# Three moves in the order of work and 220 products of the identity with itself

## The chip, the cores and the metric

One core of a Trainium2 chip. The time is device microseconds of one execution of the whole program. Engines are named as in the profile: PE (TensorE, the matmuls; PEld its weight loads), DVE (VectorE), ACT (ScalarE), POOL (GpSimd), SP (SyncE, which only issues DMAs here). Each engine works through its own queue in program order, and the queues meet only at semaphores.

## What is computed

Two layers, each an attention and a routed feed-forward block. Every block is wrapped as x = x + layernorm(block(layernorm(x))), on 1024 tokens of 256 features in f32:

```python
x = x + _layernorm(_L0_attn_ref(_layernorm(x), ...))  # linear attention, 32 heads of 64
x = x + _layernorm(_L0_ffn_ref(_layernorm(x), ...))   # routed to 1 of 8 experts, plus a shared expert
x = x + _layernorm(_L1_attn_ref(_layernorm(x), ...))  # softmax attention, 32 query and 8 key heads of 8
x = x + _layernorm(_L1_ffn_ref(_layernorm(x), ...))   # routed again

# L0 attention:  q = relu(x Wq), k = relu(x Wk), v = x Wv
# kv = k^T v;  out = (q kv) / clip(q . sum(k), 1e-6);  out Wo + bo
# routed block:  e = argmax(x router_w); score = sigmoid(max)
# h = silu(xs gate_w[e]) * (xs up_w[e]) with xs = x score;  h down_w[e] + the same form with shared weights
```

## The kernel before

The 1024 tokens are eight tiles of 128 (NT = 8), four per batch (TB = 4); "half 0" and "half 1" are the two batches. x, its normalised form xn and its transpose xT stay in SBUF. One function per engine holds that engine's whole program; the order within each is written out by hand.

A block boundary runs like this. DVE makes the block's result y tile by tile with `bn_stats` behind it (`y_tiles`), and closes a half with `close_stats(1, half)`: mean and variance, then semaphore var_ready. POOL raises the variance to the power -0.5 (`pool_rstd`, L496). DVE adds the normalised y to x (`sum_x`, L649), takes the statistics of the new x (`stats_x`, L623) and closes those with `close_stats(0, half)`; POOL makes the second rstd. ACT (`normalise`, L918) or DVE (`normalise_x`, L673) writes xn, PE transposes it (`turn_x`, L1034) and ACT copies xT out of PSUM (L903). `close_x` is `sum_x` and `stats_x` in one. `stats_x` finds the sums it must wait for by counting four back from DVE's last marked instruction.

Layer 0's attention (`pe_l0`, `dve_l0`) goes through four slices of 512 channels; the order of products is the list STREAM. For each of eight q tiles of a slice, DVE scales q by the reciprocal normaliser (L800, product BC), ACT rounds it to q_hi (L958), DVE subtracts to get q_lo (`q_low`, L751), and PE uses both in OUT (L297 to L299). In the last slice the y tiles are interleaved with BC(1, i) (`first_batch`). POOL, in `pool_l0`, sums k per slice (L550 to L555), and is then free until the first `pool_rstd`.

A routed block (`pe_moe`): shared units on PE cover the routing; POOL scatters rows by expert to DRAM (L575), SP fetches them sorted (xg), and from unit 5 on PE reads the expert numbers, turns the rows (`turn_rows`, L1203), and runs gate_up (L1186 routed, L1179 shared) and down (L1215).

Layer 1's attention (`pe_l1`, `dve_l1`, `act_l1`, `pool_l1_loop`): four tiles of qkv for batch 0 (`project_qkv`, L1424; DVE adds the bias in `take`, L1572), high and low parts stacked by ACT, DVE and POOL (k_stacked, q_stacked), turns of k and q (FIRST, L1452), then a loop of 73 steps. Step c makes four score products (`scores1`, L1466, three PSUM banks in a ring) whose maxima DVE takes (L1591); six steps later the exact scores (`scores2`, L1481), ACT's exp (L1365) and the weighing by values (L1496). Batch 1's projection rides on steps 4 to 7 (QKV_AT = 4), its xn on step 3. `outputs(n)` on DVE divides head group n by its sum (n = 15 at step 72); from step 64 batch 0's output is turned and projected, and behind the loop batch 1's (`turn_att`, `project`).

Of the kernel before, what the change touches and what calls it, by code (L numbers as in the profile page):

```python
# [19 lines left out]
F32 = mybir.dt.float32  # L20
# [4 lines left out]
ALU = mybir.AluOpType  # L25
# [3 lines left out]
P = 128  # L29
B, S, D = 2, 512, 256  # L30
NT = B * S // P
TB = S // P
# [8 lines left out]
NS = INNER // SL  # L41
CH = SL // P
# [31 lines left out]
NG = B * NKV  # L74
# [3 lines left out]
def build(nc, a, out):  # L78
    ctx = ExitStack()
    with ctx:  # L80
# [448 lines left out]
        def pool_l0(pool, link, weight_lo):  # L529
            g = nc.gpsimd  # L530
            for half in range(2):
                sl = slice(half * TB, (half + 1) * TB)
                pool.wait_ge(split_hi, half + 1)
                g.tensor_tensor(xn_lo[:, sl], xn[:, sl], xn_hi[:, sl].bitcast(F32), ALU.subtract).then_inc(split_lo, 1)
                if half == 0:
                    weight_lo("q", 0)
            pool.wait_ge(split_lo, 2)
            pool.wait_ge(xT_made, 4)
            for zero in (nk[0], nk[1], rec2[0]):
                g.memset(zero[:].bitcast(F32), 0.0).then_inc(rec_zeroed, 1)  # L540
            for s in range(NS):
                for b in range(B):

                    pool.wait_ge(dve_done, dve_through(s, ("K", b, TB - 1)))
                    hi, lo = k_hi[b][:].bitcast(F32), k_lo[b][:].bitcast(F32)
                    if s:
                        pool.wait_ge(product, made(s - 1, ("S", b, 0)))
                    if s or b:
                        pool.wait_ge(ksum_ready, s * B + b)
                    link(g.tensor_tensor(ksum_t[:], hi[:, 0:2], hi[:, 2:4], ALU.add))  # L550
                    link(g.tensor_tensor(ksum[b][:], lo[:, 0], lo[:, 1], ALU.add))
                    link(g.tensor_tensor(ksum_t[:, 1], ksum_t[:, 0], ksum_t[:, 1], ALU.add))
                    link(g.tensor_tensor(ksum_t[:, 0], lo[:, 2], lo[:, 3], ALU.add))
                    link(g.tensor_tensor(ksum_t[:, 0], ksum_t[:, 0], ksum[b][:], ALU.add))
                    g.tensor_tensor(ksum[b][:], ksum_t[:, 0], ksum_t[:, 1], ALU.add).then_inc(ksum_ready, 1)  # L555
                if s + 1 < NS:
                    weight_lo("k", s + 1)
                    weight_lo("q", s + 1)

        def pool_moe(pool, l):  # L560
            g = nc.gpsimd
# [27 lines left out]
        def vector_program(dve):  # L589
            v = nc.vector  # L590
            count = [0]
# [43 lines left out]
            def y_tiles(p, tiles, make_y):  # L635
# [3 lines left out]
                for t in tiles:  # L639
                    dve.wait_ge(y_ready, p * NT + t + 1)  # L640
                    tile_stats(y, t)

            def sum_x(p, half):

                dve.wait_ge(rstd_ready[1], 2 * (2 * p + half) + 1)
                if p:
                    dve.wait_ge(x_summed, (p - 1) * NT + (half + 1) * TB)
                for t in range(half * TB, (half + 1) * TB):
                    ins = v.scalar_tensor_tensor(x[:, t, :], y[:, t, :], rstd[1][:, t:t + 1], x[:, t, :],  # L649
                                                 ALU.mult, ALU.add)  # L650
                    if p == BLOCKS - 1:
                        ins.then_inc(last_summed, 1)
                    else:
                        mark(ins)

            def stats_x(half):

                first = count[0] - TB
                for i in range(TB):
                    dve.wait_ge(dve_chain, first + i + 1)  # L660
                    tile_stats(x, half * TB + i)
                close_stats(0, half)

# [64 lines left out]
            close_x(1, 0)  # L728
            y_tiles(1, range(6, 8), moe_y)
            close_stats(1, 1)  # L730
            sum_x(1, 1)
            l1_y = dve_l1(dve, link, mark, settle, y_tiles, close_stats, stats_x, close_x)
            normalise_x(3, 0)
            for t in range(TB, NT):
                y_tiles(2, (t,), l1_y)
# [10 lines left out]
        def dve_l0(dve, link, mark, settle, first_batch):  # L746
# [6 lines left out]
            for s, n in BY_DVE:  # L753
# [46 lines left out]
                    ins = v.tensor_tensor(q[b][:, i], q[b][:, i], pt[:], ALU.mult)  # L800
                ins.then_inc(dve_done, 1)
                if kind == "BC":
                    if i:
                        q_low(s, b, i - 1)
                    if i == CH - 1:
                        q_low(s, b, i)
                    if (s, b) == (NS - 1, 1):
                        first_batch(i)
# [211 lines left out]
        def tensor_program(pe):  # L1020
            mm = nc.tensor.matmul

            def turn_x(p, parts):

                if p == 0:
                    pe.wait_ge(consts, 4)
                for i in parts:
                    bank_no = TURN_X[p][i]
                    if bank_no in TURN_X[p][:i]:
                        pe.wait_ge(xT_ready, 4 * p + TURN_X[p].index(bank_no) + 1)  # L1030
                    for t in (2 * i, 2 * i + 1):
                        pe.wait_ge(xn_ready[t // TB], TB * p + t % TB + 1)
                        for c in range(KC):
                            last = nc.tensor.transpose(ps[bank_no][:, c * 256 + t % 2 * P:c * 256 + (t % 2 + 1) * P],  # L1034
                                                       xn[:, t, c * P:(c + 1) * P], ident[:])
                    last.then_inc(xT_made, 1)

            pe_l0(pe, turn_x)
            pe_moe(pe, 0, turn_x)
            pe_l1(pe, turn_x)  # L1040
            pe_moe(pe, 1, turn_x)

        def pe_l0(pe, turn_x):
            mm = nc.tensor.matmul
# [89 lines left out]
        def pe_moe(pe, l, turn_x):  # L1134
# [97 lines left out]
            for i in range(3, NU + 2):  # L1232
                if i < NU:
                    gate_up(i)
                if i <= NU:
                    turn_h(i - 1)
                for r in rows_at_unit(i):
                    if r == 0:
                        pe.wait_ge(expert_ready[l], 1)
                    experts[r] = pe.value_load(expert[0:1, r:r + 1], min_val=0, max_val=E - 1)  # L1240
                    turn_rows(r)
                down(i - 2)
# [171 lines left out]
        def pe_l1(pe, turn_x):  # L1414
# [114 lines left out]
            turn_x(2, range(2))  # L1529
            for t in range(TB):  # L1530
                project_qkv(t)
            for what in FIRST:
                turn(what)
            for c in range(END):
                d = c - LAG
                if c == 3:
                    turn_x(2, range(2, 4))
                if c < STEPS:
                    scores1(c, 0)
                if 0 <= d < STEPS:  # L1540
                    scores2(d, 0)
                if 0 <= d - 2 < STEPS and (d - 2) % TB:
                    weigh(d - 2, 0)
                for what in turns_at(c):
                    turn(what)
                if c < STEPS:
                    scores1(c, 1)
                if 0 <= d < STEPS:
                    scores2(d, 1)
                if QKV_AT <= c < QKV_AT + TB:  # L1550
# [6 lines left out]
                    turn_att(c - PROJ_AT)  # L1557
                if 1 <= c - PROJ_AT <= TB:
                    project(c - PROJ_AT - 1)
            for t in range(TB, NT):  # L1560
                turn_att(t)
            for t in range(TB, NT):
                project(t)

        def dve_l1(dve, link, mark, settle, y_tiles, close_stats, stats_x, close_x):
            v = nc.vector
            dve.wait_ge(l1_ordered, L1_ORDERED)
            dve.wait_ge(l1_consts, L1_CONSTS)
# [11 lines left out]
                if t:  # L1580
                    key_lo(t - 1)
            key_lo(TB - 1)
            stats_x(1)

            def maximum(c, j):

# [25 lines left out]
            for c in range(END):  # L1612
# [13 lines left out]
                if c == PROJ_AT + TB:  # L1626
                    close_stats(1, 0)
                if c == PROJ_AT + TB + 1:
                    close_x(2, 0)
            return l1_y  # L1630

        @block.sync
# [42 lines left out]
```

## Time and profile before

| | |
|---|---|
| median of 3 runs | 704.34 us (702.82 to 704.74) |
| the profiled execution | 704.51 us, span 702.8 us |
| PE busy | 606.2 us (86%), 4164 instructions |
| DVE busy | 403.2 us (57%) |
| ACT busy | 322.6 us (46%) |
| POOL busy | 201.4 us (29%) |

Times in the trace are microseconds from the start of the span. Layer 0's attention ends near 250, its routed block near 343, layer 1's attention runs from there to 594 and the last routed block to 684. The page lists busy time, the span in 40 slices of 17.57 us, and the chain of work that ended last; the timeline and the windows show a stretch in detail. A matmul's duration includes its way through the array, so the pace of a run of matmuls is read from starts, or from the chain.

### The profile page before, as it was taken

To read this page: it belongs to the slowest core of one execution; us is meant where nothing else is said; L and a number is where in the kernel's file an instruction comes from. 1 tells how busy PE (TensorE), PEld (TensorE's weight loads), DVE (VectorE), ACT (ScalarE), POOL (GpSimd) and SP (SyncE) were. 2 spreads that over 40 slices of the span, in tenths; PEclk is the share of its full clock that TensorE was granted. 3 is DMA by queue.
4 is the path that set the end of the run, shared out by engine and by line. 5 is a ranking of instruction groups with operands and counts; after the bars stand their busy time and mean duration, and the time that the engine had idled before them with its cause. 6 is when DMAs were issued, how large, how long until landed. Compare 5 with 4: busy or idle time off the path is not lost.

```text
span 702.8 us, 11372 instructions
## 1 busy us (share of the span) xinstructions
PE 606.2 (86%) x4164; PEld 396.1 (56%) x4164; DVE 403.2 (57%) x921; ACT 322.6 (46%) x637; POOL 201.4 (29%) x301
## 2 busy tenths in 40 slices
PE   3999999999999977699546999999999998759990
PEld 2878988887887743466323444444444445436650
DVE  4427525705724884133365789989899936613335
ACT  4523423523422341133232588898888873213321
POOL 5870731561360023323322031210101002131331
PEclk9999999999999999799865799999999999979995
DMA  6001100200590056223300000000000000931213
GB/s 209 31 1 54 68 1 31 90 1 31 142 144 33 1 170 231 80 68 117 110 26 0 0 2 1 1 2 1 2 2 1 1 2 21 337 122 38 79 50 120
DMA packets 40775, 42.58 MB, mean 61 GB/s; under 512 B 7633, under 2 KB 36177, under 8 KB 40721
## 3 DMA queue, kind: packets, MB, share of 16 engines
q1 hardware_dynamic: 38512, 35.81, 17.6%
q0 software_dynamic: 2208, 6.05, 2.2%
q8 instruction: 35, 0.57, 0.4%
q14 instruction: 20, 0.16, 0.1%
HBM read 30.78 MB, written 11.06 MB: 60 GB/s over the span
## 4 chain that ended last, share of the span: by engine, by line
PE 75%; DVE 9%; ACT 6%; DMA 4%; POOL 3%; issue 2%; SPq 0%; ACTq 0%; POOLq 0%; DVEq 0%
PE psum L1466 9%; PE psum L297 8%; PE psum L1496 8%; PE psum L299 8%; PE psum L298 8%; PE psum L1186 8%; PE psum L1215 5%; PE psum L1452 4%; ACT pr L1365 3%; DVE stat L623 2%; PE psum L1424 2%; POOL sorted_x L575 2%; PE psum L1126 2%; PE psum L1179 1%; PE psum L1034 1%
## 5 line engine op out<-in xcount | busy, mean ns | idle before, releaser
L1591 DVE TENSOR_REDUCE mx<-psum 128x1 f32<-128x512 f32 x256 | 158.8, 681 | 23.9 <-PE psum L1466 23.1
L1365 ACT ACTIVATE pr<-psum 128x512 f32<-128x512 f32 x256 | 138.9, 599 | 27.8 <-PE psum L1481 27.2
L1466 PE MATMUL psum<-kT,qT 32*128 32x512 f32 x256 | 81.4, 519 | 3.4 <-DVE mx L1591 2.7
L1496 PE MATMUL psum<-pr,vals 128*32 128x256 f32 x1024 | 77.6, 389 | 0.0
L1481 PE MATMUL psum<-qT,kT 32*128 32x512 f32 x256 | 66.1, 492 | 0.2 <-DVE qkv L1572 0.2
L1466 PEld LDWEIGHTS psum<-kT,qT 32*128 32x128 f32 x256 | 35.2, 190 | 50.4 <-issue 23.8
L1186 PE MATMUL psum<-w_gu,xgT 128*128 x120 | 59.1, 616 | 0.0
L581 POOL DMA_INDIRECT routed_y<-yr,xg x30 | 28.7, 958 | 87.2 <-DVE yr L831 87.2
L496 POOL TENSOR_TENSOR rstd<-var,mhalf 128x4 f32<-128x4 f32 x16 | 16.4, 1028 | 115.9 <-DVE nmean L633 115.9
L1406 POOL CAST mp<-mx 128x16 bf16<-128x16 f32 x16 | 3.1, 196 | 157.0 <-DVE mx L1591 157.0
L822 DVE SCALAR_TENSOR_TENSOR h<-psum,xg,sg 128x256 f32<-128x256 f32 x30 | 14.5, 484 | 52.4 <-ACT sg L984 52.4
L984 ACT ACTIVATE sg<-psum,xg 128x256 f32<-128x256 f32 x30 | 14.2, 473 | 64.8 <-PE psum L1186 64.8
L952 ACT ACTIVATE q<-psum 128x512 f32<-128x512 f32 x32 | 19.1, 596 | 48.8 <-PE psum L299 48.8
L297 PE MATMUL psum<-kvo_hi,q_hi 128*128 128x256 f32 x128 | 37.7, 295 | 2.8 <-DVE q_lo L751 2.8
L958 ACT ACTIVATE q_hi<-q 128x512 fp32r<-128x512 f32 x32 | 20.2, 632 | 41.3 <-DVE q L800 41.3
L1496 PEld LDWEIGHTS psum<-pr,vals 128*32 128x32 f32 x1024 | 22.2, 108 | 29.7 <-ACT pr L1365 18.3
L550 POOL TENSOR_TENSOR ksum_t<-k_hi 128x1024 f32<-128x1024 f32 x8 | 19.2, 2404 | 64.3 <-DVE k_lo L769 64.1
L1034 PE MATMUL psum<-ident,xn_id 128*128 128x128 f32 x64 | 13.4, 366 | 27.7 <-ACT xn_id L918 26.7
L299 PE MATMUL psum<-kvo_hi,q_lo 128*128 128x256 f32 x128 | 36.2, 283 | 0.0
L298 PE MATMUL psum<-kvo_lo,q_hi 128*128 128x256 f32 x128 | 36.1, 282 | 0.0
L1186 PEld LDWEIGHTS psum<-w_gu,xgT 128*128 128x128 f32 x120 | 24.0, 200 | 17.3 <-issue 15.5
L774 DVE TENSOR_TENSOR nk<-psum,same_head 128x8 f32<-128x8 f32 x16 | 1.9, 162 | 53.1 <-PE psum L1104 53.1
(206 smaller groups left out, 1366.7 us busy)
## 6 DMA issues: line engine op xcount, KB each, us to landing
w_gu<-in_L_ffn_gate_w SPq DMA_DIRECT2D x16, 256.0 KB, 5.0
w_gu<-in_L_ffn_up_w SPq DMA_DIRECT2D x16, 256.0 KB, 5.1
w_d<-in_L_ffn_down_w SPq DMA_DIRECT2D x16, 256.0 KB, 5.1
xg<-sorted_x SPq DMA_DIRECT2D x30, 129.0 KB, 2.3
sorted_x<-zeros SPq DMA_DIRECT2D x30, 128.0 KB, 4.5
wk_f<-in_L_attn_Wk SPq DMA_DIRECT2D x4, 512.0 KB, 5.2
wq_f<-in_L_attn_Wq SPq DMA_DIRECT2D x4, 512.0 KB, 5.9
wv_f<-in_L_attn_Wv SPq DMA_DIRECT2D x4, 512.0 KB, 3.7
```

The source lines that it names most:

```text
L297: nc.tensor.matmul(o, lhs[0], rhs[0], start=start, stop=False, **kw)
L298: nc.tensor.matmul(o, lhs[0], rhs[1], start=False, stop=False, **kw)
L299: return nc.tensor.matmul(o, lhs[1], rhs[0], start=False, stop=stop, **kw)
L581: g.indirect_dma_start(routed_y[l][:, :], bass.IndirectOffsetOnAxis(ap=xg[r % NXG][:, D:D + 1].bitcast(U32), axis=0), yr[r % 4][:], None). ...
L1186: last = mm(ps[2 + u % 2][:], xgT[r % 2][:, c], w_gu[:, bass.ds(experts[r], 1), c, :], start=(c == 0), stop=(c == KC - 1))
L1215: last = mm(ps[6 + u % 2][:, 0:D], hT[u % 2][:, c], w, start=(c == 0), stop=(c == FC - 1))
L1365: nc.scalar.activation(pr[d % 3][:, j], s2_bank(d, j), ACT.Exp, scale=SCALE).then_inc(exp_ready, 1)
L1452: last = nc.tensor.transpose(into[:, t * P:(t + 1) * P], src, ident[:])
L1466: mm(s1_bank(c, j), qT1[n % 2][rows, t * P:(t + 1) * P], kT[n // GH][rows, :], start=True, stop=True).then_inc(s1_made, 1)
L1481: mm(s2_bank(d, j), kT[n // GH][rows, kc * P:(kc + 1) * P], qT2[n % 2][rows, :], start=True, stop=True).then_inc(s2_made, 1)
L1496: last = mm(ps[AV_BANK][j * VW:(j + 1) * VW, cols], vals[:, n // NKV * TB + kc, n % NKV // GH * GH + j, :], pr[d % 3][:, j, cols], start=( ...
L1591: v.tensor_reduce(mx[n % 2][:, t, j:j + 1], s1_bank(c, j), AX.X, ALU.max, negate=True).then_inc(max_read, 1)
```

## The change

Three moves. First, in layer 0's last slice the eight q_lo subtractions go from DVE to POOL, behind POOL's sums of k and ahead of its first rstd. Second, at the boundary into layer 1's attention, the statistics of x's half 1 (`stats_x(1)`) are taken directly behind its sum, ahead of the four takes, and no longer behind them. Third, at the loop's end the statistics of half 0 are taken behind the loop, and only the sum stays at step 69. `stats_x` now remembers for each half where its sums stand (`sums_from`).

And a function `keep_warm(n, bank)`: n products of the 128x128 identity with itself, into a PSUM bank that nobody reads before it is written again. It stands on PE's queue: 14 at the end of layer 0's attention; 40 in each routed block behind expert_ready; 30 behind the first y tile of layer 0's routed block and 8 behind the variance of x's half 0; 4 behind each of four takes and 6 behind each of four q_stacked; 4 behind each half of the scores in the loop's steps 0 to 3; 6 ahead of the last turn of oT; 10 behind the loop.

```diff
--- before.py
+++ after.py
@@ -556,6 +556,11 @@
                 if s + 1 < NS:
                     weight_lo("k", s + 1)
                     weight_lo("q", s + 1)
+            for b in range(B):
+                for j in range(CH):
+                    pool.wait_ge(q_hi_ready, ((NS - 1) * B + b) * CH + j + 1)
+                    g.tensor_tensor(q_lo[b][:, j], q[b][:, j], q_hi[b][:, j].bitcast(F32),
+                                    ALU.subtract).then_inc(q_lo_ready, 1)
 
         def pool_moe(pool, l):
             g = nc.gpsimd
@@ -640,8 +645,11 @@
                     dve.wait_ge(y_ready, p * NT + t + 1)
                     tile_stats(y, t)
 
+            sums_from = [0, 0]
+
             def sum_x(p, half):
 
+                sums_from[half] = count[0]
                 dve.wait_ge(rstd_ready[1], 2 * (2 * p + half) + 1)
                 if p:
                     dve.wait_ge(x_summed, (p - 1) * NT + (half + 1) * TB)
@@ -655,9 +663,8 @@
 
             def stats_x(half):
 
-                first = count[0] - TB
                 for i in range(TB):
-                    dve.wait_ge(dve_chain, first + i + 1)
+                    dve.wait_ge(dve_chain, sums_from[half] + i + 1)
                     tile_stats(x, half * TB + i)
                 close_stats(0, half)
 
@@ -728,8 +735,9 @@
             close_x(1, 0)
             y_tiles(1, range(6, 8), moe_y)
             close_stats(1, 1)
-            sum_x(1, 1)
-            l1_y = dve_l1(dve, link, mark, settle, y_tiles, close_stats, stats_x, close_x)
+            close_x(1, 1)
+            l1_y = dve_l1(dve, link, mark, settle, y_tiles, close_stats, sum_x)
+            stats_x(0)
             normalise_x(3, 0)
             for t in range(TB, NT):
                 y_tiles(2, (t,), l1_y)
@@ -800,9 +808,9 @@
                     ins = v.tensor_tensor(q[b][:, i], q[b][:, i], pt[:], ALU.mult)
                 ins.then_inc(dve_done, 1)
                 if kind == "BC":
-                    if i:
+                    if i and s + 1 < NS:
                         q_low(s, b, i - 1)
-                    if i == CH - 1:
+                    if i == CH - 1 and s + 1 < NS:
                         q_low(s, b, i)
                     if (s, b) == (NS - 1, 1):
                         first_batch(i)
@@ -1036,9 +1044,19 @@
                     last.then_inc(xT_made, 1)
 
             pe_l0(pe, turn_x)
+            keep_warm(14, 0)
             pe_moe(pe, 0, turn_x)
+            pe.wait_ge(y_ready, NT + 1)
+            keep_warm(30, 2)
+            pe.wait_ge(var_ready[0], 10)
+            keep_warm(8, 2)
             pe_l1(pe, turn_x)
             pe_moe(pe, 1, turn_x)
+
+        def keep_warm(n, bank_no):
+
+            for _ in range(n):
+                nc.tensor.matmul(ps[bank_no][:, 0:P], ident[:], ident[:], start=True, stop=True)
 
         def pe_l0(pe, turn_x):
             mm = nc.tensor.matmul
@@ -1237,6 +1255,7 @@
                 for r in rows_at_unit(i):
                     if r == 0:
                         pe.wait_ge(expert_ready[l], 1)
+                        keep_warm(40, 0)
                     experts[r] = pe.value_load(expert[0:1, r:r + 1], min_val=0, max_val=E - 1)
                     turn_rows(r)
                 down(i - 2)
@@ -1529,22 +1548,34 @@
             turn_x(2, range(2))
             for t in range(TB):
                 project_qkv(t)
-            for what in FIRST:
-                turn(what)
+            for t in range(TB):
+                pe.wait_ge(qkv_ready, t + 1)
+                keep_warm(4, 3)
+            turn(FIRST[0])
+            for t in range(TB):
+                pe.wait_ge(q_stacked[0], t + 1)
+                keep_warm(6, 3)
+            turn(FIRST[1])
             for c in range(END):
                 d = c - LAG
                 if c == 3:
                     turn_x(2, range(2, 4))
                 if c < STEPS:
                     scores1(c, 0)
+                if c < QKV_AT:
+                    keep_warm(4, 3)
                 if 0 <= d < STEPS:
                     scores2(d, 0)
                 if 0 <= d - 2 < STEPS and (d - 2) % TB:
                     weigh(d - 2, 0)
                 for what in turns_at(c):
+                    if what == ("o", NG - 1):
+                        keep_warm(6, 3)
                     turn(what)
                 if c < STEPS:
                     scores1(c, 1)
+                if c < QKV_AT:
+                    keep_warm(4, 3)
                 if 0 <= d < STEPS:
                     scores2(d, 1)
                 if QKV_AT <= c < QKV_AT + TB:
@@ -1557,12 +1588,13 @@
                     turn_att(c - PROJ_AT)
                 if 1 <= c - PROJ_AT <= TB:
                     project(c - PROJ_AT - 1)
+            keep_warm(10, 3)
             for t in range(TB, NT):
                 turn_att(t)
             for t in range(TB, NT):
                 project(t)
 
-        def dve_l1(dve, link, mark, settle, y_tiles, close_stats, stats_x, close_x):
+        def dve_l1(dve, link, mark, settle, y_tiles, close_stats, sum_x):
             v = nc.vector
             dve.wait_ge(l1_ordered, L1_ORDERED)
             dve.wait_ge(l1_consts, L1_CONSTS)
@@ -1580,7 +1612,6 @@
                 if t:
                     key_lo(t - 1)
             key_lo(TB - 1)
-            stats_x(1)
 
             def maximum(c, j):
 
@@ -1626,7 +1657,7 @@
                 if c == PROJ_AT + TB:
                     close_stats(1, 0)
                 if c == PROJ_AT + TB + 1:
-                    close_x(2, 0)
+                    sum_x(2, 0)
             return l1_y
 
         @block.sync
```

## Rows read from the trace of the kernel before

**Rows 1.** The page, part 2: clock granted to TensorE, in tenths, 40 slices

```profile
PEclk9999999999999999799865799999999999979995
```

**Rows 2.** Windows: length, busy PE, PEld, DVE, ACT, POOL; granted clock, DMA, GB/s

```profile
281.00:282.00 1.00, 0.00 (x0) 0.00 (x0) 0.00 (x0) 0.00 (x0) 0.69 (x2) 0.89 0.32 112
...
385.00:386.00 1.00, 1.00 (x6) 1.00 (x6) 0.90 (x2) 0.34 (x1) 0.00 (x0) 0.50 0.00 0
```

**Rows 3.** Chain in order of time: start, us, engine, tile, line, count

```profile
210.94 0.89 PE psum L1104 x8
...
262.03 0.87 PE psum L1034 x8
```

**Rows 4.** Chain, end of layer 0's attention

```profile
245.88 0.60 DVE q L800
...
247.16 0.69 DVE q_lo L751
247.85 1.59 DVE x L649 x4
```

**Rows 5.** Groups by line and shape: busy us, mean ns; idle before

```profile
L496 POOL TENSOR_TENSOR rstd<-var,mhalf 128x4 f32<-128x4 f32 x16 | 16.4, 1028 | 115.9 <-DVE nmean L633 115.9
...
L555 POOL TENSOR_TENSOR ksum<-ksum_t 128x512 f32<-128x512 f32 x8 | 10.3, 1290 | 0.6
```

**Rows 6.** Timeline, PE and DVE, start of MoE 0: start, us, engine, line

```profile
253.66 2.08 PE L1034 MATMUL psum<-ident,xn_id 128*128 128x128 f32 x8 [3.34 <-ACT xn_id L918]
...
262.26 0.42 DVE L820 TENSOR_TENSOR h<-sg,psum 128x256 f32<-128x256 f32 x1
```

**Rows 7.** Waits: waiter, what ended it; total us, times, longest

```profile
PE psum L1203 <- DMA xg<-sorted_x: 15.7, 2, 8.0
```

**Rows 8.** Chain, first routed rows of MoE 0 and MoE 1

```profile
286.75 1.34 PE psum L1203 x4
...
289.80 2.89 PE psum L1186 x4
...
293.99 1.72 PE psum L1186 x4
...
627.53 1.36 PE psum L1203 x4
...
630.60 3.15 PE psum L1186 x4
```

**Rows 9.** Chain, from MoE 0 to the attention of layer 1

```profile
348.18 0.76 DVE y L892 x2
...
360.91 6.70 PE psum L1424 x16
...
375.09 1.10 PE psum L1452 x4
```

**Rows 10.** Timeline, DVE, first take and first maxima

```profile
363.77 0.56 DVE L1572 TENSOR_TENSOR qkv<-psum,bqkv 128x384 f32<-128x384 f32 x1 [2.28 <-PE psum L1424]
...
377.69 6.07 DVE L1591 TENSOR_REDUCE mx<-psum 128x1 f32<-128x512 f32 x10 [6.89 <-PE psum L1466]
```

**Rows 11.** Chain, the loop's first steps

```profile
376.86 0.84 PE psum L1466 x3
...
395.93 1.50 PE psum L1424 x4
...
399.15 0.43 PE psum L1466 x2
```

**Rows 12.** Timeline, PE, last turn of oT

```profile
585.86 0.63 PE L1452 MATMUL psum<-ident,oT 128*128 128x128 f32 x4 [0.81 <-ACT oT L1355]
```

**Rows 13.** Chain, loop end

```profile
585.60 1.33 DVE stat L623 x4
...
587.79 0.30 DVE xn_id L1599
...
594.90 0.44 DVE stat L623
```

## Prediction

> **What bounds the kernel now.** I read the page's line of granted clock first: it is full except in slices 16 and 35 (the middle of the two MoE layers), in 19 to 22 (from MoE 0 into the attention loop of layer 1) and in the last [rows 1]. Then the chain of the last end in order of time: between the stage boundaries it is PE, piece after piece; at each boundary it is a serial chain of DVE, POOL and ACT while PE waits, and after each wait PE works at half clock. So the kernel is bound by PE, by the boundary chains, and by the cold PE behind them. The windows show when: the clock, 1.00 for 2.4 GHz and 0.50 for 1.2, falls 3.1 us after PE stops (278.7 to 281.8), and in the loop's first steps it stays at 0.50 with PE busy for the whole microsecond [rows 2]. The sum is made stretch by stretch along the chain.
>
> **Price of a product.** A product of two 128x128 f32 operands appears as two instructions; L1104 makes four of them, eight instructions, in 0.89 us [rows 3]: 0.223 us each at full clock, 0.446 at half. A transpose is one instruction, eight in 0.87 us [rows 3]: 0.11 each. All 14 + 38 + 40 + 32 + 16 + 2 x 40 = 220 added products are thus about 49 us of PE at full clock; what counts is how much of that lies in waits.
>
> **End of layer 0.** The last slice's eight q_lo subtractions move from DVE to POOL. On DVE one costs 0.69 us and the last stands directly ahead of sum_x: the q update ends at 246.47, sum_x starts at 247.85 [rows 4]. Removing them brings that q update forward to about 245.2 (two q_lo of 0.61 on the path, less waiting for PE). But POOL's own rstd for that half is queued behind all eight moved subtractions. A POOL operation of 128x512 takes 1.29 us and rstd 1.03 [rows 5]. So from the q update's end: ACT's q_hi 0.7 (to 247.16), POOL q_lo 1.3, rstd 1.03, queue steps 0.15, in all 3.1 instead of 1.38 us; sum_x starts near 248.2, 0.35 late. Bounds: 0 (q_lo at DVE's 0.69) to 0.7 late. The 14 products (3.1 us) lie in PE's wait of 3.34 us, 250.3 to 253.7 [rows 6], which now begins some 1.7 us earlier; they should keep the clock for the router products. That gain goes again: DVE normalises the second half and then makes h(1), 262.26 to 262.68 [rows 6], and PE's next transposes wait for that h as before. PE, whose transposes ended at 262.03 + 0.87 [rows 3], was about 0.2 us later there than DVE allows, and gives that back. Sum: **+0.1 us** (-0.5 to +0.7).
>
> **Wait for the sorted rows, both MoE layers.** PE waits twice for xg, 8.0 and 7.7 us [rows 7]. expert_ready is long given, so the 40 products start at once, at full clock: 8.9 us, an overshoot of 0.9 and 1.2 us. Layer 0: rows turned from 287.65 instead of 286.75. Then at full clock four transposes 0.44, down(3) 0.86 (half of gate_up's columns), first routed gate_up 1.72 as the second took: end at 290.67. Before it ended at 289.80 + 2.89 = 292.69 [rows 8]. **-2.0 us.** Layer 1: 628.77 + 3.02 = 631.79 against 630.60 + 3.15 = 633.75 [rows 8]: **-1.95 us.** From there both run at PE's pace of about 3 us a unit, so the gain stays. Each lies between -1.4 (0.6 us more overshoot) and -2.9 (none).
>
> **From MoE 0 to attention.** The 30 products wait for the first y tile, 348.18 + 0.4 [rows 9], and start at half clock. How soon does it rise? Both MoE rows tell: gate_up of 1.72 us took 2.89 and 3.15, so 2.34 and 2.86 of those were cold and the clock rose 5.4 and 5.9 us after PE began. With 5.3: 12 cold products and 18 warm end at 358.0, after var_ready; 8 more end at 359.8. The transposes, xT's copy and the four project_qkv follow. A project at full clock is 384 columns, three quarters of gate_up's 1.72 = 1.29 us. So PE reaches the end of project_qkv at 359.8 + 0.44 + 0.14 + 0.57 + 0.04 + 5.16 = 366.2, where it was 360.91 + 6.70 = 367.6 [rows 9].
> The second repair moves the statistics of x's second half (2.05 us of DVE) ahead of the four takes. There they are covered: DVE had been idle for 2.28 us until 363.77 [rows 10]. take(0) comes after them at 363.4, and the last take waits for PE anyway. POOL's rstd, which stood ahead of the four q_lo of attention, then runs at 363.5, and the q_lo, one per take, end near 368.6. Alone, this would bring the turn of q1 from 375.09 [rows 9] to about 368.6.
> But PE has 16 products after the takes and 24 after the q_stacked waits, all in its own queue ahead of that turn, and nearly every semaphore is given before PE gets there. So: 366.2 + 40 x 0.223 + two turns of 0.44 + copy of q1 0.60 + 0.1 = 376.7 against 376.86 for the first score product [rows 11]. The repair's 6 us are spent on the products. **-0.2 us**; bounds: +1.0 if the clock rises later or the project is cold, -1.5 if the 30 and 8 end in time and products cost less.
>
> **The loop's first four steps.** Before, the first score product to the end of project_qkv(5) is 376.86 to 397.43, 20.6 us [rows 11], most of it at half clock [rows 1]. New, at full clock: a step is four score products of 0.215 [rows 11] and eight added of 0.223, 2.64 us of PE; DVE's maxima need 4 x 0.61 = 2.44 (ten in 6.07 [rows 10]). So PE sets the pace: 4 x 2.64 + turn of q1 0.6 + turn_x 0.95 = 12.1. Step 4 adds 1.4 (its last two wait for DVE's bank), project 1.3; step 5: 0.45 + 0.6 + 0.65 + 1.3. End after 17.8 us: **-2.8 us**. Bounds: -4.3 if DVE's 24 maxima and two takes set it (16.3), -1.2 if steps wait for both engines in turn.
>
> **Loop end.** The third repair takes x's statistics (585.60 to 587.60, [rows 13]) out of the way of outputs(15). But the six products before its turn start when PE ends the last weighing at 585.05 and end at 586.4, where oT had let it go at 585.86 [rows 12]. outputs(15) ends at 587.65 instead of 588.09 [rows 13]. Then the moved statistics (2.0), POOL's rstd (1.03 [rows 5] + 0.1) and normalise_x (1.35) come in series on DVE, to 592.15, where before the rstd ran beside outputs(15). Four y tiles at 0.87 (an add and a stat of 0.44 each) follow: 595.6, against 594.90 + 0.44 = 595.34 [rows 13]. The ten products (2.2 us, start of turn_att at 589.3 instead of 588.14) keep the clock for the projections but are no longer late: DVE is. **+0.25 us** (-0.6 to +0.8).
>
> **Sum.** 0.1 - 2.0 - 0.2 - 2.8 + 0.25 - 1.95 = -6.6 us. The profiled execution took 704.51 us (span 702.8 and 1.7 around it); the median of the runs is 704.34, 0.17 less. 704.5 - 6.6 = 697.9; against the median 697.8. I say **697.9**. With all terms at one end it would be 692 or 703; independent as they are, 694.5 to 701.
>
> **Rivals.**
> *Slower: identity products do not count as work for the clock.* Then each block runs cold after its first 3.1 us and PE's queue is simply longer. MoE waits: 14 products warm, 26 at 0.446, 14.8 us in place of 8, +6.7 and +6.9. The 38 cold products last 17 us from 348.6, +6.8. The 40 after project_qkv: +8 beyond. Loop: a step is 4 x 0.43 + 8 x 0.446 = 5.3, +10.5 for four. About +39: 744 us. It decides as soon as more than about a fifth of the products are cold. For it: in the trace PE was busy with 32-row scores and transposes at 0.50 in the loop's first steps [rows 1, 2], so being busy is not enough. Against: these are plain full 128x128 products, and in the trace plain full products (project_qkv, gate_up) are what ran when the clock rose. The Trainium skill's page TensorE: Matmul & The Clock Gate, section Part 4: PE-mode transpose, states that transposes by the identity do not engage the full clock; by that rule, taken over to products of the identity, this rival's result would hold. The half-clock microsecond full of transposes agrees with it for transposes; no row shows identity products. Chance 0.06.
> *Slower in the loop alone:* the 32-row scores pull the clock down in spite of eight products a step. Four steps of 5.3 us and cold turns make some 31 us of the 17.8, +13: 711 us. Against: in the later loop, with about 2 us of weighing in a step of 2.85, the clock stayed at full. 0.04.
> *Faster: a product of the identity is one instruction of 0.11 us,* as transposes are. Then nothing overshoots: -0.9 and -1.2 at xg, -4.4 before q1's turn, -1.5 in the loop: 690. Against: every f32 product of the trace that is not a transpose has two. 0.04.
> *No change:* overshoots take back what the clock gives (each wait 1 us shorter than read, first steps bound by both engines): 702.5 to 705. 0.04.
>
> **How the numbers follow.** Forecast 0.82, rivals 0.06, 0.04, 0.04, 0.04. About 0.3% (2.1 us) is what a measurement here can tell from no change. Faster 0.82 + 0.04 = 0.86, same 0.04, slower 0.10. The range: the forecast's 694.5 to 701, widened to 693 to 702 for the bounds of the terms; the slow rivals and the 690 are left out, together with edges about 0.2.
>
> **What would show it.** Granted clock 1.00 through both xg waits and first routed gate_up at 1.72; L1203's first transposes about 0.9 us after xg landed; a block of 24 products just ahead of q1's turn, with q1 not before 375; loop steps of about 2.7 to 3 us at clock 1.00; sum_x of layer 0 waiting for POOL's rstd; DVE waiting for rstd ahead of normalise_x at the loop's end. Wrong: a clock of 0.50 while identity products run, products at 0.11, or q1's turn much earlier than 375.

## The result, and the profile after

The changed kernel takes 701.21 us (median; 699.5 to 702.36) where the kernel before takes 703.2 us in the same comparison (702.18 to 704.74): ratio 0.9972, 95% interval 0.9964 to 0.9979. That is 2.0 us less; 6.6 us were forecast, so the direction held and more than two thirds of the gain is missing.

The profiled execution after took 700.17 us (span 698.4), 1.0 below its median; that of before lay 1.3 above. Of the 4.4 us between the spans, 1.97 are there before the first changed instruction has run: ACT's last copy of kx ends layer 0's third of the work at 227.54 before and at 225.57 after. So every stage below is counted from that copy, in both kernels.

The page's line of granted clock after, 40 slices, against [rows 1]:

```profile
PEclk9999999999999999999899999999999999999996
```

The dips in slices 16, 20 to 22 and 35 are gone; slice 19 keeps its 8. The line hides short falls: the windows show 0.50 from 599.6 to 602.8 after, and from 255.0 to 257.5 and 589.2 to 592.2 before, where its slices read 9. The prediction, which took it for full outside the dips, missed those two falls. PE is busy for 639.8 us (92%), 33.6 us more than before; the added products alone are 55.2 us of it. By the prediction's stages:

| end of stage | before | after | term measured | term predicted |
|---|---|---|---|---|
| last copy of kx | 227.54 | 225.57 | | |
| end of layer 0, to POOL's first scatter | 272.86 | 271.32 | +0.43 | +0.1 |
| wait for sorted rows, MoE 0, to its first y tile | 348.18 | 344.72 | -1.92 | -2.0 |
| to attention, first score | 376.86 | 373.41 | 0.0 | -0.2 |
| loop's first steps, end of project_qkv(5) | 397.43 | 393.37 | -0.6 | -2.8 |
| loop end, to x's last sums | 597.20 | 593.18 | 0.0 | +0.25 |
| start of MoE 1, router logits (no step of mine) | 606.22 | 603.68 | **+1.5** | 0 |
| wait for sorted rows, MoE 1, end of first routed gate_up | 633.75 | 629.31 | -1.9 | -1.95 |

Two lines carry the miss: the loop's first steps (2.2 us short) and a stretch that the prediction does not have at all.

The chain of the changed kernel in order of time (start, us, engine, tile, line, pieces; L1059 is a product of the identity, two instructions each), for [rows 3, 4, 8, 9, 11, 13]:

```profile
244.05 1.27 POOL q_lo L562
245.32 0.99 POOL rstd L496
...
246.33 1.70 DVE x L657 x4
...
277.18 8.93 PE psum L1059 x80
...
287.42 1.72 PE psum L1204 x4
...
345.19 11.18 PE psum L1059 x76
...
357.50 5.43 PE psum L1443 x16
362.92 3.57 PE psum L1059 x32
366.49 0.44 PE psum L1471 x4
366.93 5.36 PE psum L1059 x48
372.29 0.45 PE psum L1471 x4
...
373.92 1.09 PE psum L1059 x8
375.01 0.43 PE psum L1485 x2
375.44 1.09 PE psum L1059 x8
...
388.63 1.49 PE psum L1443 x4
...
391.87 1.50 PE psum L1443 x4
...
585.73 1.02 POOL rstd L496
...
586.78 1.38 DVE xn_id L680 x4
...
617.32 8.93 PE psum L1059 x80
...
627.60 1.72 PE psum L1204 x4
```

Read from the top: POOL's rstd stands directly behind its moved q_lo; 80 instructions of 40 products take 8.93 us (0.223 each) and the routed gate_up behind them 1.72; 38 products take 11.18; 16 and 24 products fill PE from 362.92 to 372.29, around the turn of k (366.49), with q1's turn behind; and each block of four products in the loop costs 1.09 us where four cost 0.89.

The timeline after (start, us, engine, line, operation; in brackets the idle time before and who ended it):

```profile
364.46 0.73 POOL L1342 TENSOR_TENSOR qs<-qkv,qs 128x256 f32<-128x256 f32 x1 [0.56 <-ACT qs L1336]
...
375.47 1.29 DVE L1622 TENSOR_REDUCE mx<-psum 128x1 f32<-128x512 f32 x2 [0.23 <-PE psum L1485]
...
592.21 3.70 PE L1197 MATMUL psum<-shared_gu,xT 128*128 128x512 f32 x8
597.27 0.44 PE L1213 MATMUL psum<-ident,h 128*128 128x128 f32 x2 [1.36 <-DVE h L828]
598.63 1.57 PE L1042 MATMUL psum<-ident,xn_id 128*128 128x128 f32 x8 [0.93 <-DVE xn_id L680]
```

POOL ends the last q_stacked at 365.2, and q1's turn comes 7 us later. In the loop DVE waits 0.23 us ahead of each pair of maxima [rows 10]: PE sets the pace, as forecast, but at 3.02 us a step. At the start of MoE 1 PE waits 1.36 us for h and, after 0.44 us of work, 0.93 us for xn. Before, the first of these waits was 0.59 us:

```profile
601.29 0.44 PE L1195 MATMUL psum<-ident,h 128*128 128x128 f32 x2 [0.59 <-DVE h L820]
```

The windows after say what follows (length; PE, PEld, DVE, ACT, POOL; clock, DMA, GB/s), the transposes of 1.57 us among it (1.32 before):

```profile
598.00:599.00 1.00, 0.36 (x3) 0.34 (x4) 0.93 (x3) 0.12 (x1) 0.46 (x3) 1.00 1.09 368
...
600.00:601.00 1.00, 1.00 (x5) 0.91 (x5) 0.00 (x0) 0.76 (x2) 0.00 (x0) 0.50 1.09 381
```

### The profile page after: what moved, and what is told of

Its sections match the earlier page's. It is cut to its first block, busy times and chain, and to the rows that moved or that the text cites. A ratio compares the mean times of both kernels' runs of the same rounds, so it can differ in the third digit from the quotient of the medians.

```text
span 698.4 us, 12252 instructions
## 1 busy us (share of the span) xinstructions
PE 639.8 (92%) x4604; PEld 439.5 (63%) x4604; DVE 398.6 (57%) x913; ACT 322.1 (46%) x637; POOL 212.0 (30%) x309
## 4 chain that ended last, share of the span: by engine, by line
PE 81%; DVE 8%; ACT 6%; DMA 2%; POOL 2%; issue 1%; ACTq 0%; POOLq 0%; SPq 0%; DVEq 0%
PE psum L1515 9%; PE psum L297 8%; PE psum L1485 8%; PE psum L299 8%; PE psum L298 8%; PE psum L1204 7%; PE psum L1059 7%; PE psum L1233 5%; PE psum L1471 4%; ACT pr L1384 3%; PE psum L1197 2%; DVE stat L628 2%; PE psum L1144 2%; PE psum L1443 2%; PE psum L1213 1%
## 5 line engine op out<-in xcount | busy, mean ns | idle before, releaser
L1485 PE MATMUL psum<-kT,qT 32*128 32x512 f32 x256 | 76.6, 494 | 2.3 <-DVE mx L1622 1.6
L1485 PEld LDWEIGHTS psum<-kT,qT 32*128 32x128 f32 x256 | 32.9, 182 | 45.3 <-issue 22.1
L1059 PE MATMUL psum<-ident 128*128 128x128 f32 x440 | 55.2, 286 | 5.3 <-DVE y L900 5.3
L1059 PEld LDWEIGHTS psum<-ident 128*128 128x128 f32 x440 | 52.9, 200 | 8.3 <-DVE y L900 5.7
L1204 PE MATMUL psum<-w_gu,xgT 128*128 x120 | 56.4, 593 | 0.0
```

Source lines behind the costliest of these rows:

```text
L1059: nc.tensor.matmul(ps[bank_no][:, 0:P], ident[:], ident[:], start=True, stop=True)
L1204: last = mm(ps[2 + u % 2][:], xgT[r % 2][:, c], w_gu[:, bass.ds(experts[r], 1), c, :], start=(c == 0), stop=(c == KC - 1))
L1485: mm(s1_bank(c, j), qT1[n % 2][rows, t * P:(t + 1) * P], kT[n // GH][rows, :], start=True, stop=True).then_inc(s1_made, 1)
```

## The experiments

Each kernel is the changed one with the edit shown, unless it says otherwise. Medians stand beside those of the kernel before from the same comparison (702.55 to 703.62), and kernels of different comparisons are set against each other by their ratios. What a stage gained is read from the profiles, counted from the last copy of kx as above; a negative number is time gained on the kernel before:

| gain up to (us) | first scatter | first y of MoE 0 | first maxima | last y of attention | logits of MoE 1 |
|---|---|---|---|---|---|
| the change | +0.43 | -1.49 | -1.77 | -2.04 | -0.57 |
| order_only | +0.44 | -0.07 | -5.26 | -5.53 | -3.90 |
| products_only | -0.12 | -1.75 | -0.43 | -1.53 | -1.53 |
| no_entry | +0.43 | -1.39 | -7.72 | -6.15 | -6.17 |
| entry_cover | +0.46 | -1.64 | -8.21 | -8.46 | -6.86 |
| fill_moe1 | +0.43 | -1.68 | -1.55 | -1.89 | -1.91 |
| last_qlo_dve | -1.23 | -3.18 | -3.69 | -3.94 | -2.60 |
| no_third | +0.46 | -1.38 | -1.14 | -2.17 | -2.16 |
| best | -1.25 | -2.89 | -10.12 | -10.40 | -10.41 |
| best_no_third | -1.25 | -3.10 | -10.34 | -11.41 | -11.41 |

### The two halves of the change alone

order_only: `keep_warm` issues nothing; the waits around it stay.

```diff
-            for _ in range(n):
+            for _ in range(0):
```

> The three moves alone, no products. Theory (each product block costs its place in PE's queue; the moves have a worth of their own): against the kernel before, +0.4 us at the end of layer 0, 0 at both waits for sorted rows, -5.5 us at the turn of q1 (the q_stacked of attention end near 365.5 of the changed kernel's trace, where the turn came at 372.3 behind 40 products), 0 in the loop's first steps (half clock as before, some 20 us from the first score to the end of project_qkv(5)), -0.3 at the loop's end: 703.2 - 5.4 = 697.8 us, faster than the changed kernel by 3.4. Rival (the gain of the changed kernel is that of the products, the moves bring nothing): 703 us.

Measured: 701.3 us, ratio 0.9976 (0.9962 to 0.999), 1.6 us less than before. Neither number was met. The moves do bring q1's turn forward (its copy comes 5.3 us sooner). The 0.4 us lost at layer 0's end are made up by the first y of MoE 0, but 1.6 go at the start of MoE 1. The profiled execution still shows 4.3 us at its end and lies 2.0 us below its median; why the median keeps only 1.6 stays open. Its four executions below 700 us have a mean granted clock of 0.943 to 0.945 and the other eight 0.938 to 0.941, but no trace shows where the clock falls in those.

products_only: the order of before, with all 220 products where the change has them and none of its three moves.

> The order of before with all 220 products of the change, none of its three moves. Theory: moves and products spend the same wait ahead of q1's turn, so the products alone bring nearly what both bring: 2.0 and 1.9 us at the two waits for sorted rows, 0.7 in the loop, some 0.3 ahead of it, less up to 1.5 at the start of layer 1's routed block and 0.4 at the loop's end: 699.5 us. Rival: the two add; both give 2.0 and the moves alone 1.6, so that the products alone give 0.4: 702.2.

Measured: 699.54 us, ratio 0.9946 (0.9932 to 0.996), 4.1 us less. So the products alone bring 4.1, the moves alone 1.6, and both together 2.0: **the moves make the kernel with the products slower** (the intervals of products_only and of the change do not meet). The timeline of PE in products_only shows the place at which they contend:

```profile
368.44 5.62 PE L1051 MATMUL psum<-ident 128*128 128x128 f32 x48 [1.35 <-POOL qs L1334]
373.90 0.60 PE L1463 MATMUL psum<-ident,qs 128*128 128x128 f32 x4
```

Even here, where POOL ends its last q_stacked only at 370.4, the 24 products run as one block and hold q1's turn until 373.9.

### The products ahead of q1's turn

no_entry takes the 16 and 24 products out and leaves their waits; entry_cover puts nine there without waits:

```diff
-            for t in range(TB):
-                pe.wait_ge(qkv_ready, t + 1)
-                keep_warm(4, 3)
+            keep_warm(6, 3)
             turn(FIRST[0])
-            for t in range(TB):
-                pe.wait_ge(q_stacked[0], t + 1)
-                keep_warm(6, 3)
+            keep_warm(3, 3)
             turn(FIRST[1])
```

> The changed kernel without the 16 and 24 products between project_qkv and the turn of q1. Theory: the turn of q1 follows the last q_stacked, 365.3 instead of 372.3, 7.0 us earlier; the clock is still up there (PE waits only some 2 us) and the loop's products hold it: 701.2 - 7.0 = 694.2 us. Rival (the 40 products are what keeps the clock for the loop): the first score products run at half clock and the loop's products with them, some 5 us lost again: 699 us.

Measured: 694.89 us, ratio 0.9892 (0.9873 to 0.991).

> The changed kernel with 6 products behind project_qkv and 3 behind the turn of k in place of 16 and 24, both without a wait ahead of them. Theory (products are free as long as they end before the wait does, and 9 fit between the end of project_qkv and the last q_stacked): the turn of q1 comes as early as without products, about 7 us ahead of the changed kernel, and at full clock; the loop's first two blocks take 1.09 us instead of 2.00 and 1.78: 692 us. Rival (the clock falls all the same): 694.9 us as without the 40.

Measured: 694.02 us, ratio 0.9876 (0.9858 to 0.9893). Chain of no_entry:

```profile
366.30 0.74 POOL qs L1342
...
367.38 1.10 PE psum L1471 x4
...
369.95 2.00 PE psum L1059 x8
```

and of entry_cover:

```profile
364.23 1.34 PE psum L1059 x12
...
366.87 0.45 PE psum L1471 x4
...
368.49 1.09 PE psum L1059 x8
```

Taking the 40 products out frees some 6 us, as the theory said: the second move was worth that all along, and the products had spent it. Without any cover PE idles there, q1's turn takes 1.10 us and the loop starts at half clock (2.00 us a block); nine products keep turn (0.45) and blocks (1.09) at full clock. The profile of entry_cover gains 2.3 us at the last y of attention over no_entry, of which 1.6 goes again at the start of MoE 1, so that the medians differ by less than their intervals. entry_cover fell short of its 692 by that.

### The loop's first steps

no_loop leaves out the 32 products of steps 0 to 3, loop_four keeps one block of four a step (behind `scores1(c, 1)`), and loop_eight makes it one block of eight:

```diff
-                if c < QKV_AT:
-                    keep_warm(4, 3)
...
                 if c < QKV_AT:
-                    keep_warm(4, 3)
+                    keep_warm(8, 3)
```

> The changed kernel without the 32 products in the loop's first four steps. In the changed kernel a block of four took 1.09 us there instead of 0.89 and the time from the first score product to the end of project_qkv(5) was 19.9 us. Theory (the products are dear and the clock, up through the 40 products just ahead, lasts for a part of the steps): 17 to 18.5 us, 701.2 - 2.2 = 699.0 us. Rival (without them the clock falls at once): 20.6 us as before, 701.9 us.

Measured: 700.92 us, ratio 0.9977 (0.9967 to 0.9988): the 32 products are worth nothing that can be measured. Windows of no_loop:

```profile
376.00:378.00 2.00, 1.59 (x5) 0.56 (x4) 2.00 (x5) 0.00 (x0) 0.00 (x0) 1.00 0.00 0
378.00:380.00 2.00, 2.00 (x6) 1.19 (x6) 2.00 (x4) 0.00 (x0) 0.00 (x0) 0.52 0.00 0
```

Without them DVE's maxima set the pace (busy 2.00 of the 2 us from 376, PE 1.59), and the clock does fall, at 378; from the first maxima to take(5) it is 19.8 us against 19.4 with them. What the clock gives, the products take.

> The changed kernel with one block of four products in each of the loop's first four steps instead of two. Theory (a block costs 1.09 us between score products, and four products a step still hold the clock): PE's step is 0.86 + 1.09 = 1.95 us, under DVE's 2.44, so DVE sets the pace; first score product to the end of project_qkv(5) 17 us instead of 19.9: 698.4 us. Rival (four a step don't hold the clock): it falls in the second step and the stretch takes some 20 us: 701.3 us.

Measured: 702.68 us, ratio 1.0016 (0.9993 to 1.004). A miss: the clock fell twice in the stretch,

```profile
380.00:382.00 2.00, 2.00 (x9) 1.42 (x8) 0.78 (x2) 0.00 (x0) 0.00 (x0) 0.50 0.00 0
390.00:392.00 2.00, 2.00 (x4) 1.18 (x4) 1.33 (x3) 0.00 (x0) 0.20 (x1) 0.50 0.00 0
```

so that it paid for products and for cold scores both.

> The changed kernel with the eight products of each of the loop's first four steps in one block. Theory (the 0.2 us over 4 x 0.223 is a price of each change between score products and products): a block of eight takes 1.98 us instead of 2 x 1.09, 0.8 us less over four steps: 700.4 us. Rival (each product costs 0.27 us there, whatever stands beside it): the block takes 2.18 us and nothing changes: 701.2 us.

Measured: 702.8 us, ratio 0.9998 (0.9987 to 1.001). A miss in the other way. Chain of loop_eight:

```profile
376.00 1.98 PE psum L1059 x16
377.98 0.47 PE psum L1485 x2
378.45 0.69 DVE mx L1620
...
379.18 0.49 PE psum L1485
379.67 1.98 PE psum L1059 x16
```

The block itself is as expected, 8 x 0.223 + 0.2 = 1.98. But a step takes 3.67 us: the third bank of the ring is free only when DVE has taken a maximum, so scores, a maximum and the block follow one another instead of running side by side.

best_loop_two is the version best (below) with blocks of two.

> The same with blocks of two products, not four, behind each half of the scores in the loop's steps 0 to 3. Theory: a block costs 0.2 us beyond its products, so 0.65 instead of 1.09; a step is then 2 x (0.43 + 0.65) = 2.16 us of PE and DVE's four maxima of 0.61 set the pace, about 2.5 instead of 3.0 us a step: 2.0 us less, 688.8. Rival: with half the products the clock falls in the scores, as with one block of four per step: project_qkv(4) at 2.86 us instead of 1.5, and the time 1 to 2 us above that of four per block, 692.

Measured: median 691.45 us, ratio 0.9814 (0.9773 to 0.9855, without the longest execution). Three executions took 687.79 to 689.16 us at a mean granted clock of 0.985 to 0.986, and three 693.74 to 699.69 at 0.966 to 0.974: both theories are seen, in different executions. Its chain, in the profiled one, starts as the first has it and its windows go on as the second:

```profile
366.26 0.64 PE psum L1061 x4
366.90 0.64 PE psum L1491 x2
```

```profile
366.00:368.00 2.00, 2.00 (x12) 1.40 (x10) 1.70 (x3) 1.67 (x4) 0.00 (x0) 1.00 0.00 0
368.00:370.00 2.00, 2.00 (x10) 1.33 (x8) 1.98 (x4) 0.00 (x0) 0.00 (x0) 0.72 0.03 8
370.00:372.00 2.00, 2.00 (x8) 1.21 (x6) 1.29 (x2) 0.00 (x0) 0.00 (x0) 0.50 0.00 0
```

Two, four and eight products cost 0.64, 1.09 and 1.98 us: 0.22 each, and 0.2 for the block. With blocks of two the clock holds only sometimes.

### The start of MoE 1

fill_moe1 puts products into the two waits.

```diff
+            if l:
+                keep_warm(6, 0)
             turn_h(0)
+            if l:
+                keep_warm(4, 0)
```

> The changed kernel with 6 products ahead of the first turn of h and 4 ahead of the turns of xn's half 1 in the second routed block, where PE waited 1.36 and 0.93 us and the clock then fell. Theory (the clock that fell there cost 1.5 us): clock 1.00 from 597 to 604, down(0) 0.86 instead of 1.71 and logits 1.03 instead of 1.32, 701.2 - 1.4 = 699.8 us. Rival (the half clock there is hidden behind DVE): 701.2 us.

Measured: 699.45 us, ratio 0.996 (0.9944 to 0.9975). That interval still meets the change's; the profile decides: the clock stays at 1.00, and the loss of 1.5 us between the last y of attention and the logits is gone (-1.89 to -1.91). So the clock was the cause of that loss. no_third asks what made the wait long enough:

```diff
-            l1_y = dve_l1(dve, link, mark, settle, y_tiles, close_stats, sum_x)
-            stats_x(0)
+            l1_y = dve_l1(dve, link, mark, settle, y_tiles, close_stats, close_x)
...
-                    sum_x(2, 0)
+                    close_x(2, 0)
```

> After the change without its third move: the statistics of x's half 0 stand at step 69 again, ahead of outputs(15). Theory: with PE warm the loop's end is set by PE (turn of oT, ten products, turns, projection), and the moved statistics, rstd and normalise_x make DVE's y tiles 0.8 us late; undone, the last y tile comes 3.7 us after the projection's start instead of 4.5, PE waits 0.6 us for h instead of 1.4 in the routed block behind it, and its clock stays up there (1.5 us): 701.2 - 0.8 - 1.5 = 698.9. Rival: the clock falls there whatever the order at the loop's end, because PE is there sooner in the warm kernel; then 700.4 or more.

Measured: 698.77 us, ratio 0.9947 (0.9931 to 0.9963). Its timeline of PE, and its windows:

```profile
598.85 0.44 PE L1212 MATMUL psum<-ident,h 128*128 128x128 f32 x2 [0.59 <-DVE h L827]
600.22 1.32 PE L1041 MATMUL psum<-ident,xn_id 128*128 128x128 f32 x8 [0.93 <-DVE xn_id L680]
```

```profile
600.00:602.00 2.00, 1.78 (x12) 1.36 (x13) 1.37 (x5) 1.02 (x2) 0.12 (x1) 1.00 1.05 361
```

The wait for h is 0.59 us instead of 1.36, the clock stays at 1.00, and the loss is 0.0. By the ratios the kernel is 1.8 us faster than the change. From the first maxima to the last y of attention the kernel gains 1.0 where the change gains 0.3. **In the profiles the third move costs the warm kernel 0.8 us at the loop's end and 1.5 behind it.** The table bears it out: the three rows that lack the move (products_only, no_third, best_no_third) gain 1.0 to 1.1 over that stretch (those that have it some 0.3, and no_entry, whose loop starts at half clock, loses 1.6), and lose nothing at the start of MoE 1. Those that have it and no fill lose 1.3 to 1.6 there, with one exception: no_entry waited 1.35 and 0.93 us, too, and kept its clock in its profile.

### The end of layer 0

last_qlo_dve gives the last of the eight subtractions back to DVE.

```diff
-                for j in range(CH):
+                for j in range(CH - b):
...
-                    if i == CH - 1 and s + 1 < NS:
+                    if i == CH - 1 and (s + 1 < NS or b == B - 1):
+                        if s + 1 == NS:
+                            dve.wait_ge(q_lo_ready, NS * B * CH - 1)
                         q_low(s, b, i)
```

> The changed kernel with the very last of the eight moved q_lo subtractions back on DVE. Theory (the first move gains nothing because POOL's rstd stands behind the last q_lo): DVE makes it in 0.7 us, POOL's rstd is long done, and sum_x starts 1.5 us earlier, and with it the rest: 699.7 us. Rival (DVE's chain there hides it, or PE's turns are late anyway): 701.2 us.

Measured: 698.07 us, ratio 0.9934 (0.9917 to 0.9951). Its chain:

```profile
244.15 0.64 ACT q_hi L968
...
244.88 0.69 DVE q_lo L759
245.57 1.58 DVE x L657 x4
```

x's sum follows q_lo at once, the rstd being ready; the scatter comes 1.7 us sooner than after the change, and 1.2 sooner than before. The median gained more than the 1.5 us expected; four of the six executions had a higher granted clock than the profiled one (last section).

### All repairs together

best joins entry_cover, fill_moe1 and last_qlo_dve; best_no_third also undoes the third move.

> After the change with three repairs at once: nine uncoupled products in place of 16 and 24 ahead of q1's turn, ten products in the start of layer 1's routed block, and the last q_lo back on DVE. Theory: the three losses lie in different stretches of one chain and add: 694.0 us (the nine products alone) less 1.6 (the routed block's start) less 1.6 (the end of layer 0) = 690.8, between 689.5 and 691.5. Rival: part of it is waited away again further on, as the moves' gain was: 692.5 or more.

Measured: 690.31 us, ratio 0.9814 (0.9799 to 0.9829), 13.3 us less than before: the three losses add, as the first theory had it.

> The version with the three repairs (690.3 us) without the third move. Theory: there the ten products in the routed block hold the clock already, so only the 0.8 us of the late y tiles come back: 689.5. Rival: the third move pays once the clock is held, since DVE's statistics are out of the way of outputs(15): 691.

Measured: 689.73 us, ratio 0.9821 (0.9804 to 0.9838). In the profile it is 1.0 us ahead at the last y of attention (-11.41 against -10.40), but the intervals overlap: with the clock held, the runs do not tell the two apart.

## Why the prediction was only partly right

**Price of a product.** Held: 0.223 us, two instructions, 440 in all. The rival of 0.11 us is out.

**The clock.** Held: the 38 products took 11.18 us, which is what a rise of the clock some 5.3 us after their start gives (the windows grant 0.50 from 345 to 350 and 1.00 from 351); all at half clock they would take 17. The slow rival, at 744 us, was that identity products do not count. The Trainium skill's page TensorE: Matmul & The Clock Gate, section Part 4: PE-mode transpose, has that for transposes by the identity; carried over to products of the identity it does not hold, as the 11.18 us show. No run here has transposes by themselves. The other slow rival, in the loop alone, did not come either, though one argument against it was weak: the weighing of the later loop is 1.2 us of a step (8.34 of the 20 us from 450), where the prediction had about 2.

**End of layer 0.** The mechanism held (POOL's rstd behind the moved q_lo, sum_x 0.5 late, 0.35 forecast). The quarter of a microsecond that PE was to give back behind it did not come: +0.4 in place of +0.1, inside its bounds. That the 14 products kept the clock there is in part luck: no_entry, no_third, loop_four and loop_eight run the same program up to there, and in their profiles it fell all the same (0.50 from 255 to 257 in loop_eight and no_third).

**Waits for the sorted rows.** Both held: -1.9 and -1.9 for -2.0 and -1.95.

**MoE 0 to attention.** Held, and shown by taking the products out: the second move's 6 us were there and were spent on the 16 and 24 products. What was forecast here was a loss in plain sight: nine products in place of 40 give 6.7 us by the ratios.

**The loop's first four steps: the term that was mis-sized.** Forecast were 17.8 us from the first score to the end of project_qkv(5), for a step of 2.64 us of PE; it took 19.96, for a step of 3.02. Each of the eight blocks cost 1.09 us and not 0.89, which is 1.6 us, and the two projections between scores 1.49 and 1.50 and not 1.29, which is 0.4: together 2.0 of the 2.2. The price stood in my own rows: 395.93 in [rows 11] is a projection between scores at 1.50 us. I had priced it at three quarters of gate_up, from a place where nothing but full products surround it, and the blocks in the same way from L1104 [rows 3].

**Loop end.** On its face the term held (0.0 for +0.25, inside its bounds), and for the reason given: DVE's statistics, POOL's rstd and normalise_x come in series (585.73 and 586.78 in the chain above). But it was read against before, and not against the same kernel without the move, where the end comes 0.8 us sooner.

**The step that was missing.** I followed DVE's lateness up to the last y tile and stopped. PE now ends the shared gate_up at 595.9, ahead of DVE; its wait for h grows from 0.59 us to 1.36. Between 595.9 and 599.4 PE is busy for 1.21 us, with nothing but turns of h and xn; then the clock falls, and 1.5 us of the routed block's start go, for which the prediction had no term. The prediction asked of every wait that it filled how long PE stands; it did not ask it again of the waits that the change lengthens.

In sum: 2.2 us of the loop, 1.5 at the start of MoE 1, 0.3 at layer 0's end, 0.2 ahead of the loop and 0.1 at the two waits for rows, less 0.2 by which the loop's end came out better, make 4.1; the terms measured in the stage table come to -2.5, 4.1 short of the 6.6.

## What to carry to other kernels

Fill a wait with less work than it holds, and price the filler behind its real neighbours: a block among 32-row scores costs 0.2 us more than the same block among full products, and forty products ahead of a turn cost the whole gain of the move that had brought it forward. Where a reordering and a filler aim at one wait, measure each alone: here the products alone gave 4.1 us, the order alone 1.6, both 2.0. When PE gets faster, go down the list of its waits once more, since those that it now reaches too soon are where the clock can fall next.

## What the runs showed of the hardware

A change between 32-row score products and full 128x128 products costs about 0.2 us a block, whatever its length (0.64, 1.09 and 1.98 us for two, four and eight products; 1.50 for a projection of 1.29). The Trainium skill's page TensorEngine Tiling (Array Packing), section Key Properties, says that changing the tiling mode drains TensorE. The 0.2 us agree with that; that it is a drain is not shown by a run.

PE busy all the time does not keep the clock at 2.4 GHz: in best_loop_two PE was busy for the whole of 366 to 370, with 32-row scores and blocks of two products, and the granted clock went from 1.00 to 0.72 and then 0.50. Nor does every pause lower it: in loop_eight it was 1.00 from 375 to 387 with PE busy for 10.37 of the 12 us. With two blocks of four products a step it stayed at 1.00 in every profile in which it was up when the loop began; with one block of four it fell, and with two blocks of two it fell in the profiled execution while others came out 4 to 6 us sooner.

Waits of the same length do not always cost the clock: 1.35 to 1.67 us for h and 0.93 for xn, with 0.44 us of work between them, cost it in the profiles of the change and of six other kernels, and 1.35 and 0.93 us left it alone in no_entry. Executions of one kernel differ, too: two of last_qlo_dve took 699.41 and 699.45 us at a mean granted clock of 0.982, the other four 697.24 to 698.21 at 0.987 to 0.988. The profiled one, of 699.45, has the fall at the start of MoE 1; that the four lack just this fall is not shown.
